# Graph layer: one gather in 28 moved from GpSimd's indirect DMA to single-row transfers of SyncE

## What was changed

In seven chunks (12, 18, ..., 48) GpSimd leaves out the gather of the fourth group. SyncE fetches that group's 128 rows instead: it loads the group's dst numbers into one partition, reads them into registers, up to eight at a time, and issues one transfer of 200 bytes for each. It does 22 rows in each of its turns (18 in every sixth), from turn 2 to turn 43. The ring of gathered chunks has 11 places instead of 12. VectorE's wait for a chunk counts the gathers that are left, and in those seven chunks also the 128 transfers.

```diff
--- before.py
+++ after.py
@@ -30,11 +30,17 @@
 NT = NCH * C
 RING = 4
 PEEL = RING + 1
-TG = 12
+TG = 11
 AHEAD = 12
 TAIL = 4
 ARING = 3
 PACE = 3
+HT = C - 1
+HSTEP = 6
+HROWS = 22
+HFROM = 2
+HCH = tuple(range(AHEAD, NCH, HSTEP))
+HG = 8
 BLOCKS = C * (C + 1) // 2
 
 W = H + 2
@@ -81,7 +87,7 @@
 LAST = 6
 
 
-def gnn_resnorm(nc, x, table, src_row, dst_col, src_col, weight, attr, z_rows, z_before, w1, b1, w2, emb_t, adapt_t,
+def gnn_resnorm(nc, x, table, src_row, dst_row, dst_col, src_col, weight, attr, z_rows, z_before, w1, b1, w2, emb_t, adapt_t,
                 gamma, beta, out):
     sums = nc.dram_tensor("sums", (SUM_ROWS, S), F32, kind="Internal").ap()
     ctx = ExitStack()
@@ -149,6 +155,7 @@
         assert at[0] <= end
         at[0] = end
         cols = carve(NT, I32)
+        hrow = carve(P, I32, parts=1)
         tg = [carve3(C, W) for _ in range(TG)]
         idx = [carve(C, I32) for _ in range(RING)]
         zb = carve(C, BF16)
@@ -244,6 +251,8 @@
         s_gp = sem("s_gp")
         s_mask = sem("s_mask")
         s_moved = sem("s_moved")
+        s_hrow = sem("s_hrow")
+        s_htg = [sem(f"s_htg{n}") for n in range(2)]
         s_idx = sem("s_idx")
         s_m1 = sem("s_m1")
         s_m2 = sem("s_m2")
@@ -317,6 +326,28 @@
             for n in range(2, CLEARS):
                 sp.dma_start(sums_p[:, n * CLEAR_J * S:(n + 1) * CLEAR_J * S], clear).then_inc(s_zero, 16)
 
+            def hand(m, lo):
+
+                c = HCH[m]
+                if lo == 0:
+                    sp.wait_ge(s_hrow, 16 * (m + 1))
+                    if m >= 2:
+                        sp.wait_ge(s_zb, HCH[m - 2] + 1)
+                    sp.wait_ge(s_msg, c - (TG - 1))
+                hi = min(lo + HROWS, P)
+                for g in range(lo, hi, HG):
+                    n = min(HG, hi - g)
+                    _, rows = nc.values_load_multi_w_load_instructions(hrow[0:1, g:g + n], engines=(sp.engine,), min_val=0, max_val=N - 1,
+                                                                                   skip_runtime_bounds_check_because="node numbers")
+                    for i in range(n):
+                        sp.dma_start(tg[c % TG][g + i:g + i + 1, HT, :], table[bass.ds(rows[i], 1), :]).then_inc(s_htg[m % 2], 16)
+
+            def hand_row(m):
+
+                c = HCH[m]
+                sp.dma_start(hrow[:, :], dst_row[c * C + HT:c * C + HT + 1, :]).then_inc(s_hrow, 16)
+
+            hand_row(0)
             for k in range(NCH - PEEL):
                 if k >= PACE:
                     sp.wait_ge(s_pool, k - PACE + 1)
@@ -327,6 +358,11 @@
                     sp.wait_ge(s_set, SET_TOTAL)
                 lo = k * CJ
                 sp.dma_start(xc[:, lo:lo + CJ, :], x_v[:, lo:lo + CJ, :]).then_inc(s_xp[k % RING], 16)
+                m, part = (k - HFROM) // HSTEP, (k - HFROM) % HSTEP
+                if k >= HFROM and m < len(HCH):
+                    hand(m, part * HROWS)
+                    if part == HSTEP - 1 and m + 1 < len(HCH):
+                        hand_row(m + 1)
             load(NCH - 1)
 
             sp.wait_ge(s_xpad, 1)
@@ -422,6 +458,8 @@
                     pool.wait_ge(s_col, 16)
                 if t == 0 and c >= TG:
                     pool.wait_ge(s_msg, c - (TG - 1))
+                if c in HCH and t == HT:
+                    return
                 pool.indirect_dma_start(tg[r][:, t, :], None, table, bass.IndirectOffsetOnAxis(
                     ap=cols[:, g:g + 1], axis=0)).then_inc(s_tg[r], 16)
 
@@ -676,7 +714,10 @@
 
             def partner(c, f):
 
-                dve.wait_ge(s_tg[f % TG], (c // TG + 1) * 64)
+                dve.wait_ge(s_tg[c % TG], sum(16 * (C - (k in HCH)) for k in range(c % TG, c + 1, TG)))
+                if c in HCH:
+                    m = HCH.index(c)
+                    dve.wait_ge(s_htg[m % 2], 16 * P * (m // 2 + 1))
                 if f >= 1:
                     dve.wait_ge(s_bc, c)
                 V.tensor_copy(zb, tg[f % TG][:, :, H + 1].bitcast(I32)).then_inc(s_zb, 1)
@@ -988,6 +1029,7 @@
         "in_x": x,
         "in_table": table,
         "in_src_row": src_p.reshape(NCH, EC),
+        "in_dst_row": dst_p.reshape(NT, P),
         "in_cols": dst_p.reshape(NT, P).T,
         "in_src_col": src_p.reshape(NT, P).T,
         "in_weight": padded(edge_weight, 0).reshape(NT, P).T,
```

## The computation

```python
gate = silu(edge_attr @ W1.T + b1) @ W2.T + b2                 # (E, 48)
adapt = sum(emb[z[src]] * (emb[z[dst]] @ adaptW.T), -1)        # (E, 1)
gate = gate + adapt
cw = where(d < 6, 0.5 * (cos(pi * d / 6) + 1), 0)
mj = node_mult[dst]
msg = gate * h[dst] * (cw * mj)[:, None]
agg = segment_sum(msg, src, N); tot = segment_sum(mj, src, N)
y = layernorm(h + agg / clip(tot, 1e-8)) * gamma + beta
out = layernorm(h + y)
```

## Baseline

| | us |
|---|---|
| median of 3 executions | 926.18 (926.0 to 926.69) |
| the profiled execution's own time | 927.74 |
| its span in the profile | 925.6 |
| GpSimd (POOL) busy | 771.2, 83% of the span |
| VectorE (DVE) busy | 654.0, 71% |
| TensorE (PE) busy | 647.3, 70% |
| ScalarE (ACT) busy | 498.5, 54% |

### Profiler output for the unedited kernel

How to read it: one execution, slowest core, us unless ns; L and a number is a source line. 1 busy time by engine, 2 the same in 40 slices (tenths; PEclk the granted TensorE clock), 3 DMA queues, 4 the chain that set the end, 5 groups by cost and what they waited for, 6 DMA issues and landing times.

```text
span 925.6 us, 14089 instructions
## 1 busy us (share of the span) xinstructions
PE 647.3 (70%) x3490; PEld 503.0 (54%) x3490; DVE 654.0 (71%) x2214; ACT 498.5 (54%) x1466; POOL 771.2 (83%) x551
## 2 busy tenths in 40 slices
PE   0658755777777667677756848772488888888885
PEld 0547655777676656566756747771244444444442
DVE  5556766666666666665555636670799999999994
ACT  0627544444444444444433424420388888888887
POOL 7778888888888888888888788765899999999992
PEclk9877777666666776765656555665699999999998
DMA  8995544444444444444434434322434444444432
GB/s 268 416 389 126 93 77 77 83 81 83 83 83 82 82 83 82 82 83 82 83 49 82 81 50 83 32 13 28 130 111 146 146 146 153 156 155 156 146 109 108
DMA packets 76091, 106.41 MB, mean 115 GB/s; under 512 B 36978, under 2 KB 55938, under 8 KB 74242
## 3 DMA queue, kind: packets, MB, share of 16 engines
q1 hardware_dynamic: 40416, 94.75, 30.8%
q0 software_dynamic: 34496, 9.96, 14.9%
q10 hardware_dynamic: 1122, 1.04, 0.4%
HBM read 61.92 MB, written 43.79 MB: 114 GB/s over the span
## 4 chain that ended last, share of the span: by engine, by line
POOL 44%; issue 28%; DVE 12%; DMA 12%; ACT 2%; PE 1%; DVEq 0%; POOLq 0%; SPq 0%; ACTq 0%
POOL sums L439 28%; POOL arena L425 15%; DMA sums<-arena 11%; DVE vsum L782 3%; DVE ss L794 3%; DVE arena L825 1%; DVE arena L829 1%; DVE rs L800 1%; ACT arena L565 1%; DVE rs L821 1%; DVE rt L816 1%; PE ps L950 0%; DVE rm L806 0%; DMA arena<-sums 0%; DVE ss L788 0%
## 5 line engine op out<-in xcount | busy, mean ns | idle before, releaser
L439 POOL DMA_INDIRECT sums<-arena x196 | 311.5, 1589 | 69.8 <-issue 58.6
L425 POOL DMA_INDIRECT arena<-in_table,arena x196 | 196.8, 1004 | 59.6 <-issue 52.3
L894 PE MATMUL ps<-arena 128*128 128x196 bf16 x784 | 129.4, 354 | 98.5 <-ACT arena L501 98.2
L907 PEld LDWEIGHTS ps<-arena 128*128 128x128 f32 x980 | 171.1, 265 | 10.8 <-DVE arena L760 2.6
L894 PEld LDWEIGHTS ps<-arena 128*128 128x128 bf16 x784 | 108.0, 143 | 112.8 <-ACT arena L501 105.2
L907 PE MATMUL ps<-arena 128*128 128x49 f32 x980 | 164.8, 341 | 2.5 <-DVE arena L760 2.5
L501 ACT ACTIVATE arena<-arena 128x512 bf16<-128x512 int32 x196 | 129.7, 712 | 24.1 <-DMA arena<-in_attr 12.3
L565 ACT ACTIVATE arena<-ps,rs 128x48 f32<-128x48 f32 x644 | 140.5, 339 | 0.0
L508 ACT ACTIVATE arena<-ps,arena 128x512 bf16<-128x512 f32 x49 | 33.6, 686 | 154.9 <-PE ps L852 154.9
L470 POOL TENSOR_TENSOR arena<-arena,rt 128x816 f32<-128x816 f32 x46 | 105.6, 2295 | 5.8 <-DVE rt L816 5.8
L950 PE MATMUL ps<-vsum,mean_w 128*128 128x480 f32 (+1 forms) x184 | 74.9, 530 | 37.9 <-DVE vsum L782 37.9
(11 more groups left out here) (108 smaller groups left out, 1094.3 us busy)
## 6 DMA issues: line engine op xcount, KB each, us to landing
sums<-xc SPq DMA_DIRECT2D x14, 1372.0 KB, 23.4
out<-arena SPq DMA_DIRECT2D x45, 408.0 KB, 2.6
xc<-in_x SPq DMA_DIRECT2D x44, 408.0 KB, 4.6
arena<-in_src_row SPq DMA_DIRECT2D x49, 256.0 KB, 3.3
arena<-sums SPq DMA_DIRECT2D x45, 220.5 KB, 2.8
arena<-sums SPq DMA_DIRECT2D x45, 196.0 KB, 2.7
arena<-in_attr SPq DMA_DIRECT2D x49, 80.0 KB, 4.0
arena<-in_table,arena POOLq DMA_INDIRECT x196, 4.2
```

The lines of the kernel that those rows point to most:

```text
L425: pool.indirect_dma_start(tg[r][:, t, :], None, table, bass.IndirectOffsetOnAxis(ap=cols[:, g:g + 1], axis=0)).then_inc(s_tg[r], 16)
L439: pool.indirect_dma_start(sums, bass.IndirectOffsetOnAxis(ap=idx[r][:, t:t + 1], axis=0), agg[q][:, t, :], None, compute_op=ALU.add).then_ ...
L894: last = mm(p_look[g][:, b * ZW:(b + 1) * ZW], above[f % 2][:, k, t * P:(t + 1) * P], zdiff[:, k, :], start=(k == 0), stop=(k == ZK - 1))
L907: last = mm(p_agg[:, k * S:(k + 1) * S], mk[:, o:o + P], rhs[:, t, :], start=(t == k), stop=(t == C - 1))
```

## Measured

The kernel now needs 7.7% more time.

The changed kernel takes 999.1 us (median of 4; 997.96 to 1000.16) against 926.43 us: a ratio of 1.0774, 95% interval 1.0752 to 1.0796. That is 72.7 us slower.

A forecast was written before the change was run, and what follows sets the result against it. GpSimd, writing gather and scatter descriptors one after the other, was taken to set the time, with SyncE barely keeping up. 926.2 less 9.1 for seven gathers plus 1 for landings gave 918.1: predicted 918 us, range 916 to 927 us.

The forecast's parts named there:

- A gather off GpSimd's chain is worth 1.30 us, seven 9.1 us: On GpSimd, each gather costs 1.00 us plus 0.30 of issue; taking seven off its chain saves 9.1 us.
- the landing that it charged for: Before GpSimd's scatters, the previous turn's landing sometimes shows in six turns left with two gathers: 1 us in all.
- A row on SyncE costs 0.45 us: On SyncE, a single-row transfer takes 0.333 us, plus 0.056 and 0.029 of register work and a gap: some 0.45 us.
- The loads before it cost at most 1.5 us a turn: On SyncE, three transfers that it issued already before the change make at most 1.5 us a turn.
- SyncE will keep up, barely: SyncE's turn takes 11.4 us, without three unpriced register reads, against GpSimd's 11.9, so SyncE just keeps pace.
- the lead: SyncE's start some four turns ahead, near 48 us, letting it lose about 1 us a turn over 42 turns.
- SyncE can fall 48 us behind before anything waits: SyncE starts near 48 us ahead, so nothing waits for its loads of rows, attributes and x until that is lost.
- The ring of 11 costs nothing: Cutting the ring of gathered chunks to 11 places should cost nothing, as VectorE finishes messages ahead of the scatters.
- The strongest way to the other side: At 0.60 us per row with read share, SyncE's turn is 14.7 us; kernel near 995 us; slower's chance 0.18.
- The term without a price: SyncE's three reads into registers each turn, which no profile row prices; left out of the 11.4 us sum.

## Review

### Why the prediction was wrong

The measured outcome, 7.7% slower, has one cause: **SyncE could not make 22 transfers and three register reads in the time that GpSimd takes for a turn.** From its first read at 66.6 us to its last row at 678.6 us its 42 turns took 612 us, 14.6 us each, against 11.9 us, and in its loop it waited for nothing but 6.5 us. So the loads of edge attributes that it issues in the same loop came late, ScalarE waited 331.7 us for them, and GpSimd 79.0 us for ScalarE. With GpSimd making all 196 gathers beside this work the kernel took 997.9 us, as slow as with seven gathers less; with one register read in a turn instead of three (and 560 register operations fewer) but all 896 transfers it took 923.4 us, against 928.5 us of the kernel before beside it.

- *A gather off GpSimd's chain is worth 1.30 us, seven 9.1 us.* Right in the profile: with one register read a turn, so that SyncE keeps up, GpSimd's gathers take 8.8 us less than in the kernel before with nothing but its ring cut to 11 places, traced on the same chip. But 4.1 us came back before and in the scatters, where the forecast charged 1 us, and 0.55% was left. In that run the landing that it charged for showed behind only one of the six turns with two gathers (2.24 us of idle time, where the kernel with the ring of 11 had 1.22); the rest came in other places. The forecast also read the kernel before wrongly there: landings reached past the gathers twice, by 1.02 and 0.95 us, not once.
- *A row on SyncE costs 0.45 us.* Nearly right: 0.41 us, as the transfer of one row issues in 0.228 us, where the one priced from took 0.333.
- *The loads before it cost at most 1.5 us a turn.* Right but for the start: 0.37, 0.42 and 0.42 us with their gaps make 1.35 us in nearly every turn, but 9.4 us in the first turn with rows.
- *SyncE will keep up, barely (its turn is 11.4 us without the reads, GpSimd's 11.9).* This step failed. The sum was 11.4 of 11.9 us without the three reads, which had no row, and the forecast let about 1 us a turn pass as covered by the lead. The reads took 159 us in all, 1.26 us each, 3.8 us a turn. Half of the turns had reads about twice as long, because they started 8 bytes past a multiple of 16 bytes from the start of their tile. With every turn's reads at multiples the reads took 103 us and the kernel 949.6 us, so even without the long ones they were too much; with every turn's reads 8 bytes past, 218 us and 1064.6 us.
- *SyncE can fall 48 us behind before anything waits.* Mis-sized. SyncE's loop ended at about 576 us before and 680 us after, some 105 us later, and the node stage's first fetch moved from 645.5 to 717.8 us, 72 us later. So 33 us of lead were used up. Its first register read also came only at 66.6 us: the three transfers before it took 9.4 us, and for 3.6 us more it waited for the first node numbers, which were issued at 33.9 us behind 14 transfers of 1372 KB.
- *The ring of 11 costs nothing.* Right: alone it gave a ratio of 0.9996 (0.9985 to 1.0007).
- *The strongest way to the other side*, 0.60 us for a row with its share of the read, 14.7 us a turn and 995 us: this is what happened. A row with its share took 0.41 + 159/896 = 0.59 us. That its time came so near 999.1 us is partly luck: it had SyncE 118 us late with a lead of 48, and measured were 105 and 33, two errors that cancel. The forecast gave the slower side a chance of 0.18. The term without a price turned out at 3.8 us, where by the forecast's own sum 0.5 us was left in the turn.

### What to carry to other kernels

Work handed to an engine that looks idle has to fit in its loop together with what others wait for from that loop: sum its turn from durations of every instruction in it, and when a kind has no row, ask how large it may be before the engine sets the time (here 1.5 us a turn for three reads, with rows at 0.41 us and 1.35 us of other transfers), rather than leave it out. Keep a loop that feeds others well under the pace of the loop it feeds; with 16 rows and two reads a turn, in five chunks instead of seven, the same idea gained 0.4% (ratio 0.9957, 0.994 to 0.9974). Lay numbers that a sequencer reads into registers so that each read starts where reads were seen to be short.

### What the runs showed of the hardware

- SyncE's read of eight 4-byte numbers from SBUF into registers took 0.7 to 1.0 us when it began at a multiple of 16 bytes behind the start of the tile, and 1.8 to 2.1 us when it began 8 bytes past one; a read of six took 0.97 to 1.16 and 1.5 to 1.7 us, and the read of the last two numbers 0.6 to 0.9 us in either place. With the same instructions, and the numbers and the tiles behind them moved by 8 bytes, 126 reads took 218.5 us instead of 103.2 and the kernel 1064.6 us instead of 949.6. Offsets of 4 and 12 bytes were not tried, and why it is so stays open, and so does why six numbers took longer than eight.
- A transfer of one row of 200 bytes held SyncE for 0.228 us (median), those of many partitions in the same loop for 0.37 to 0.42 us. The time shown for such an instruction is not that of its data: the attributes held the queue for 0.42 us and landed 4.1 us after issue. The Trainium skill, "Perfetto Trace Analysis", section "DMA Instruction — HWDGE (DVE, Sync)", says that the data movement by the DMA engines is not in the time that the profile shows for such an instruction. The trace agrees with its 0.42 and 4.1 us.
- Seven times VectorE sat idle before it took up a chunk whose rows SyncE fetched, 22.7 us in all. That wait was not the cause: SyncE was already working without a pause, and the chain that ended last ran through SyncE there. No run takes the wait away by itself: with all gathers back on GpSimd and SyncE's rows sent to a tile that nobody reads, VectorE still waited for their landing, 21.3 us in all.
